# One full-float32 P·V per head in column tiles, and 1/sum through HBM, in a decoder of 16 attention items

### Which function is being tuned?

```python
# L0: cross attention, 16 heads of 64, no mask, no 1/sqrt(d)
normed = x * rsqrt(mean(x**2) + 1e-6) * norm_w
q, k, v = split_heads(normed @ wq), split_heads(ctx @ wk), split_heads(ctx @ wv)
x = x + merge(softmax(q @ k.T) @ v) @ wo
# L1: self attention (mask S x S), cross attention (mask over keys), FFN; 16 heads of 32, biases
x = layernorm(x + mha(x, x, tgt_mask));  x = layernorm(x + mha(x, ctx, src_mask))
return layernorm(x + relu(x @ w1.T + b1) @ w2.T + b2)
```

### What does the change do?

P·V is one float32 product: v is copied once from its bank into `values` (VectorE), the transposed probabilities once into one of 7 buffers of `pT` (ScalarE, or VectorE for the 36 heads written u in the plan). `attend` runs once for 128 output rows (2 heads of 64 or 4 of 32), with each head's result at its own partitions of one bank. The merge by ScalarE and VectorE, GpSimd's spreading and its zeroing of windows are gone. The row sums of an item are turned by one transpose, inverted by VectorE, written to HBM and read back broadcast over the rows of each head; VectorE multiplies them in as it takes the output from its bank. The plan is new throughout.

```diff
@@ the plan, two stretches of it
-s35 m7.1 a31 t32 nv7 t33
-s36 k9a e35 out7 k9b e36
-s37 t34 e37 a32 zero1.0 a33 wo7.0
-s38 wo7.1 t35
-s39 e38 t36 e39 inv8 a34 zero1.1 v9a
-s40 v9b
-s41 e40 t37 a35 a36 sa1.0 sa1.1
+s35 q9b k9a e35 m7
+s36 k9b out7 e36 u34 v9a
+s37 v9b e37
+s38 t35 wo7.0 u36 +wo4 e38
+s39 wo7.1 e39 t37
+s40 p8.0 nv8 e40 sa1.0 sa1.1
+s41 res.sa0 t38 e41
...
@@ sync
+                elif e[0] == "job" and e[1][0] == "nv":
+                    i = e[1][1]
+                    heads = HU[ITEMS[i][0]]
+                    sp.wait_ge(s_job_done, JOB[e[1]] + 1)
+                    if i >= 2:
+                        sp.wait_ge(s_inv_rep[i % 2], 32 * (i // 2))
+                    sp.dma_start(bounce[i % 2, 0:heads].rearrange("h (t q) -> t h q", t=TB),
+                                 inv_row[turned_rows(i), :]).then_inc(s_bounce[i % 2], 16)
+                elif e[0] == "rep":
...
+                    sp.wait_ge(s_bounce[i % 2], 16 * (i // 2 + 1))
+                    wait_from(sp, s_scaled, i - 1)
+                    for c in range(CU):
+                        rows_of = bounce[i % 2, c * per:(c + 1) * per].unsqueeze(1).to_broadcast([per, d, S])
+                        sp.dma_start(inv_rep[:, i % 2, c, :], rows_of).then_inc(s_inv_rep[i % 2], 16)
@@ tensor
                 elif kind == "nv":
-                    pe.wait_ge(s_inv_rep, i + 1)
-                    mm = transposes(bank, [inv_rep[:, t * S + c * P:t * S + (c + 1) * P] for c in range(CU) for t in range(TB)])
+                    pe.wait_ge(s_exp, TB * G0[i + 1])
...
+                    mm = transposes(bank, [turned_columns(i)])
...
-            def attend(g):
...
-                for n in range(2):
-                    pe.wait_ge(s_pT_lo if n else s_pT_hi, g + 1)
-                    for kb in range(TB):
-                        mm = pe.matmul(out_ps[c][:, side * S:(side + 1) * S], v_windows(i)[:, kb, j * P:(j + 1) * P],
-                                       pT[n][:, g % 2, kb, :], start=r % 64 == 0 and kb == 0 and n == 0,
-                                       stop=(r + d) % 64 == 0 and kb == TB - 1 and n == 1)
+            def attend(i, c):
+                d = HEAD[ITEMS[i][0]]
+                per = P // d
+                first = G0[i] + c * per
+                if c == 0:
+                    pe.wait_ge(s_job_done, JOB[("v", i)] + 1)
+                    wait_from(pe, s_scaled, i - 1)
+                for g in range(first, first + per):
+                    wait_copied(pe, g)
+                for kb in range(TB):
+                    for j in range(per):
+                        at = c * P + j * d
+                        mm = pe.matmul(out_ps[i % 2][j * d:(j + 1) * d, c * S:(c + 1) * S],
+                                       values[:, i % 2, kb, at:at + d], pT[:, (first + j) % NPT, kb, :],
+                                       start=kb == 0, stop=kb == TB - 1)
                 mm.then_inc(s_pv, 1)
@@ vector (and, for the heads written t, scalar)
-            def probsT_lo(g):
-                dve.wait_ge(s_pT_hi, g + 1)
-                dve.tensor_tensor(pT[1][:, g % 2, :, :], two(probsT_ps[g % 2]), pT[0][:, g % 2, :, :],
-                                  ALU.subtract).then_inc(s_pT_lo, 1)
-
-            def merge(i, c):
...
+            def scale_output(i):
+                dve.wait_ge(s_pv, CU * (i + 1))
+                dve.wait_ge(s_inv_rep[i % 2], 32 * (i // 2 + 1))
+                dve.tensor_tensor(o_sum[:, :, :], two(out_ps[i % 2]), inv_rep[:, i % 2, :, :], ALU.mult).then_inc(s_scaled, 1)
+
+            def copy_probsT(g):
+                dve.wait_ge(s_probsT, g + 1)
+                wait_pT_free(dve, g)
+                dve.tensor_copy(pT[:, g % NPT, :, :], two(probsT_ps[g % 2])).then_inc(s_pT_dve, 1)
```

More of the change, by code:

```diff
@@ L29 @@
 MASKED = -1e30
+SUMS = 16
 RSQRT_SEED = float(0x5F3759DF)
@@ L131 @@
[L131 to L146, removed]
@@ L195 @@
-y13
-y14 ln4.rsqrt ln4.scale ln5.stats res.ffn1 ln5.center ln5.rsqrt ln5.scale
-y15
+f0 *cT0 +k0 +q0 f1 rms0 f2 k0a *xT0 k0b *v0 sumsq0 q0a f3 q0b *xT1 v0a v0b +cT1
+s0 rms1 *k1 q1a e0
+s1 sumsq1 q1b e1 *q1 k1a t0 k1b t1
+s2
+s3 v1a v1b p0.0 *k2 e2 u2 e3 nv0 t3 e4
+s4 p0.1 rep0 e5
+s5 +wo0 k2a k2b
+s6 *v2
+s7 q2a +v1 q2b t4 k3a e6 k3b v2a +wo1 e7 m0 v2b
+s8 t5 nv1
+s9 q3a out0 +q2 e8 q3b t6 +q3 e9 v3a u7 v3b p1.0 p1.1
+s10 e10 t8 rep1 k4a
+s11 k4b u9 e11 wo0.0 +k3 u10
+s12 m1 u11 q4a
+s13 e12 q4b e13 nv2 rep2 u12 p2.0 p2.1
@@ new lines @@
+s14 wo0.1 out1 +v3 q5a
+s15 e14 q5b t13 wo1.0 e15 wo1.1 v4a m2 e16 u14 v4b nv3
+s16 e17
+s17 k5a t15 out2 k5b u16
+s18 +wo2 p3.0 p3.1 rep3 k6a k6b
+s19 u17 wo2.0 wo2.1 u18 e18 m3
+s20
+s21 e19 nv4 e20 v5a t19 v5b e21 out3 t20 p4.0 *k4
+s22 u21 rep4 wo3.0 e22
+s23 e23 q6a q6b +wo3 m4 wo3.1 u22 +q4 p4.1 out4
+s24 t23 e24
+s25 e25 v6a v6b wo4.0 nv5 p5.0 p5.1
+s26 wo4.1
+s27 q7a m5 q7b e26 out5 rep5 k7a e27 u24 k7b +v4 wo5.0 u25
+s28 u26
+s29 +q5 v7a v7b e28 wo5.1 +cT2.0 p6.0 e29 sa0.0 sa0.1
+s30 t27 t28 nv6 k8a k8b rep6 e30 q8a q8b
@@ new lines @@
+s31 t29 m6 v8a out6 p6.1 p7.0 mask.sa0 v8b wo6.0
+s32 nv7 +v5 e31 u30 u31 wo6.1
+s33 e32 rep7 t32 q9a +k5 e33
+s34 p7.1 u33 e34
+s35 q9b k9a e35 m7
[5 more added lines that the diff above has]
+s41 res.sa0 t38 e41
+s42 u39 q10a u40 e42 q10b
+s43 k10a m8 rep8 +wo5 p8.1
+s44 e43 out8 k10b t41 t42
+s45 wo8.0 u43 e44 e45 +q6
+s46 t44
+s47 u45 wo8.1 p9.0 nv9 mask.sa1 rep9
+s48 e46 u46 e47 q11a e48 +k6
+s49 t47 e49 q11b v10a *q7 e50 u48 v10b p9.1
@@ new lines @@
+s50 k11a m9
+s51 out9 k11b
+s52 e51 t49 e52 e53 u50 wo9.0
+s53 wo9.1 t51 e54 e55 ln0.stats t52 v11a
+s54
+s55 ln0.center v11b ln0.rsqrt k12a
+s56 +v6
+s57 ln0.scale u53 e56 k12b e57 t54 nv10 p10.0 u55
+s58 ca0.0 t56
+s59 e58 ca0.1 rep10 t57 p10.1
+s60 e59 *v7 q12a e60
+s61 t58 m10 q12b
+s62 res.sa1 e61 out10 e62 u59 v12a u60 v12b +k7 e63 wo10.0 e64
+s63 u61 u62 wo10.1 p11.0 mask.ca0 nv11
+s64 k13a t63
+s65 k13b u64 rep11 q13a e65
+s66 p11.1
+s67 e66 m11 t65 q13b v13a out11 e67 v13b +wo6
+s68
+s69 +cT2.1 e68 wo11.0 wo11.1 t66 ln1.stats t67
@@ new lines @@
+s70 e69 t68 e70 p12.0 ln1.center
+s71 k14a e71 ln1.rsqrt res.ca0
+s72 u69 e72 ln1.scale k14b nv12 t70 t71 rep12
+s73 +wo7 u72 ca1.0 ca1.1
+s74 p12.1 q14a
+s75 u73 e73
+s76 e74 e75 m12 q14b
+s77 out12 v14a e76 u74 v14b u75 e77
+s78 t76
+s79 e78 e79 wo12.0 t77 p13.0 res.ca1 mask.ca1 u78 nv13 e80 rep13
+s80
+s81 wo12.1 u79 e81 *w1.1 k15a +w1.0 t80
+s82 +w2.0
+s83 m13 p13.1 e82 k15b out13 q15a
+s84 e83 q15b t81 wo13.0 e84 e85 t82 e86
+s85
+s86 wo13.1 t83 ln2.stats
+s87 ln2.center v15a ln2.rsqrt t84 v15b
@@ new lines @@
+s88
+s89 e87 nv14 rep14 +w1.3 t85 ln2.scale e88 t86 p14.0 u87 e89
+s90 t88 ffn0.0 ffn0.1 e90 +w2.1
+s91 e91 p14.1 +w2.2 u89
+s92 e92 t90 h0a u91 m14
+s93 out14 h0b e93 t92 e94 p15.0
+s94 wo14.0 u93
+s95 h1a *w1.2 e95 *w2.7 h1b u94 +w1.6 h2a h2b nv15 *w2.3 t95
+y0 h3a h3b m15 rep15 +w1.5 out15 wo14.1 +w1.4 p15.1
+y1
+y2 res.ffn0 wo15.0 *w2.5 *w1.7 wo15.1 h4a *w2.4 h4b
+y3 +w2.6 h5a h5b
+y4 h6a
+y5 ln3.stats ln3.center h6b ln3.rsqrt h7a ln3.scale h7b
+y6 ffn1.0 ffn1.1
+y7 ln4.stats ln4.center h8a h8b h9a ln4.rsqrt h9b h10a
@@ L198 @@
+y8 h10b ln4.scale h11a h11b h12a h12b h13a
+y9 h13b
+y10 h14a
+y11 h14b h15a
+y12 h15b ln5.stats ln5.center ln5.rsqrt
+y13
+y14
+y15 ln5.scale res.ffn1
 """
 LAYER_NAME = {"sa": SA, "ca": CA, "ffn": FFN}
-HEAD_STAGES = {"s": "scores", "e": "exp", "t": "tr", "a": "att", "f": "fill"}
+HEAD_STAGES = {"s": "scores", "e": "exp", "t": "tr", "u": "tr", "f": "fill"}
 def entry(token):
@@ L226, in entry @@
         return ("res", LAYER_NAME[part[:-1]], int(part[-1]))
+    if kind == "p":
+        return ("att", int(n), int(part))
     if kind == "m":
-        return ("merge", int(n), int(part))
-    if kind == "zero":
-        return ("zero", int(n), int(part))
+        return ("scale", int(n))
     if kind == "mask":
@@ L243 @@
 for _n, _name in enumerate(JOBS):
-    JOB_HI[_name] = sum(x[0] not in ("wo", "nv") for x in JOBS[:_n + 1])
+    JOB_HI[_name] = sum(x[0] not in ("wo", "nv", "v") for x in JOBS[:_n + 1])
 PIECES = [e[1] for e in SCHEDULE if e[0] == "piece"]
@@ L248 @@
 WARM_UP = 40
+NPT = 7
+PT_DVE = {int(token[1:]) for token in PLAN.split() if token[0] == "u"}
 DVE_LO = {entry(token)[1] for token in PLAN.split() if token[0] == "*"}
@@ L267, in lo_count, with group_of @@
     return sum(2 if x in SPLIT else 1 for x in mine[:mine.index(name)]) + (half + 1 if name in SPLIT else 1)
+COPIED = [sum((n in PT_DVE) == (g in PT_DVE) for n in range(g + 1)) for g in range(NH)]
+def group_of(g):
+    i = item_of(g)
+    return CU * i + (g - G0[i]) * HEAD[ITEMS[i][0]] // P
 def pack_row_groups(layer):
@@ L325, with decoder @@
 NCOL = COL_B1 + F // P
-def decoder(nc, x, acts, w, cols, rows, mask_k, mask_qk, out):
+def decoder(nc, x, acts, w, cols, rows, mask_k, mask_qk, bounce, out):
     with ExitStack() as ctx:
@@ L342, in decoder @@
         S_W = 2 * PIECE
-        V_AT = 4 * S_W
-        V_W = {layer: HU[layer] * P for layer in HEAD}
```

(103 more changed lines are left out.)

202 lines of the change are left out of this document (38 added, 164 removed).

### Where does the old version spend its time?

One profiled execution on the slowest core, in us unless ns is written; L12 is line 12 of the kernel. 1 busy time (PEld: TensorE's weight loads), 2 busy tenths in 40 slices (PEclk: granted clock), 3 DMA queues, 4 the chain that ended last, 5 costly groups with the idle time before them and its releaser, 6 DMA issues.

```text
span 432.6 us, 9127 instructions; the slowest of 8 cores (430.4 to 432.6 us)
## 1 busy us (share of the span) xinstructions
PE 420.7 (97%) x3190; PEld 394.9 (91%) x3190; DVE 331.3 (77%) x776; ACT 303.0 (70%) x778; POOL 124.2 (29%) x165
## 2 busy tenths in 40 slices
PE   8999999999999999999999999999999999999994
PEld 8899999999998999999999999889889889899893
DVE  2798877787978888888999799989998665545036
ACT  3689686579675688798878886989799754232240
POOL 0236222003010435044071075314472422505000
PEclk9999999999999999999999999999999999999999
DMA  7935321340411076516560639046570641000001
GB/s 205 317 113 170 123 98 50 111 152 8 148 48 51 11 185 190 130 48 155 179 170 0 148 100 253 3 118 176 120 215 34 196 145 50 0 2 2 0 34 64
DMA packets 18173, 46.75 MB, mean 108 GB/s; under 512 B 2768, under 2 KB 3792, under 8 KB 18128
## 3 DMA queue, kind: packets, MB, share of 16 engines
q1 hardware_dynamic: 18128, 46.17, 36.9%
HBM read 32.53 MB, written 1.05 MB: 78 GB/s over the span
## 4 chain that ended last, share of the span: by engine, by line
PE 80%; DVE 10%; DMA 4%; issue 2%; SPq 2%; ACT 2%; DVEq 0%; ACTq 0%
PE job L286 47%; PE out L838 8%; PE probsT L821 7%; PE scores L286 5%; PE probsT L286 5%; PE scores L789 3%; PE scores L811 2%; DMA rows_sb<-in_acts 2%; PE job L664 2%; DVE scores L1220 2%; DVE pT_lo L1233 2%; DMA pack<-nat 2%; SPq L647 1%; DVE nat L1165 1%; ACT probs L974 1%
## 5 line engine op out<-in xcount | busy, mean ns | idle before, releaser
L286 PE MATMUL job<-region,ring 128*128 128x256 f32 x960 | 125.8, 285 | 1.1 <-DVE region L1044 0.9
L286 PEld LDWEIGHTS job<-region,ring 128*128 128x128 f32 x960 | 118.6, 191 | 2.4 <-DVE region L1044 1.1
L1054 POOL TENSOR_TENSOR ring<-stage,ring 128x1024 fp32r<-128x1024 f32 x25 | 60.2, 2419 | 69.5 <-ACT ring L910 69.4
L1233 DVE TENSOR_TENSOR pT_lo<-probsT,pT_hi 128x512 fp32r<-128x512 f32 x96 | 64.8, 682 | 8.4 <-ACT pT_hi L982 7.6
L982 ACT ACTIVATE pT_hi<-probsT 128x512 fp32r<-128x512 f32 x96 | 56.7, 600 | 16.3 <-PE probsT L821 8.3
L974 ACT ACTIVATE probs<-scores,neg_max 128x256 f32<-128x256 f32 x128 | 59.4, 475 | 6.3 <-DVE neg_max L1220 4.4
L821 PE MATMUL probsT<-ident,probs 128*128 128x128 f32 x384 | 56.3, 273 | 0.0
L1092 POOL COPY inv_rep<-inv_sum 128x512 f32<-128x512 f32 x16 | 12.8, 797 | 137.9 <-DVE inv_sum L1229 117.9
L1220 DVE CUSTOM_DVE_ANT_0 scores<-scores,mask_add 128x256 f32<-128x256 f32 x128 | 51.4, 441 | 0.1
L286 PE MATMUL job<-ring,region 128*128 128x256 f32 x384 | 51.2, 285 | 0.0
L286 PEld LDWEIGHTS job<-ring,region 128*128 128x128 f32 x384 | 47.7, 191 | 0.6 <-DVE nat L1165 0.2
(11 more groups left out here) (148 smaller groups left out, 738.8 us busy)
## 6 DMA issues: line engine op xcount, KB each, us to landing
stage<-in_w SPq DMA_DIRECT2D x47, 512.0 KB, 3.9
pack<-nat SPq DMA_DIRECT2D x96, 128.0 KB, 2.4
rows_sb<-in_rows SPq DMA_DIRECT2D x3, 768.0 KB, 7.0
stage<-in_acts SPq DMA_DIRECT2D x4, 512.0 KB, 4.8
rows_sb<-in_acts SPq DMA_DIRECT2D x2, 512.0 KB, 11.6
x<-in_x SPq DMA_DIRECT2D x2, 512.0 KB, 12.2
out<-x SPq DMA_DIRECT2D x3, 256.0 KB, 2.0
rows_sb<-in_w SPq DMA_DIRECT2D x1, 512.0 KB, 10.5
```

Source lines behind the costliest of these rows:

```text
L286: mm = pe.matmul(out, lhs[a], rhs[b], start=first and n == 0, stop=last and n == 2)
L1054: ins = eng.tensor_tensor(lo[:, rest], raw[:, rest], hi[:, rest], ALU.subtract)
L1233: dve.tensor_tensor(pT[1][:, g % 2, :, :], two(probsT_ps[g % 2]), pT[0][:, g % 2, :, :], ALU.subtract).then_inc(s_pT_lo, 1)
```

### How long did it take before?

| | before |
|---|---|
| time, median of 3 | 434.5 us |
| profiled execution: its span | 432.6 us (cores 430.4 to 432.6) |
| PE busy (matmul), instructions | 420.7 us, 97%, x3190 |
| PE weight load busy | 394.9 us, 91% |
| VectorE busy | 331.3 us, 77%, x776 |
| ScalarE busy | 303.0 us, 70%, x778 |
| GpSimd busy | 124.2 us, 29%, x165 |
| granted TensorE clock, mean of the cores | 0.996 to 0.999 |
| chain that ended last | PE 80%, DVE 10%, DMA 4%, ACT 2% |

### Did it help?

Slower: a run takes 6.5% more time than it did.

The changed kernel takes 462.6 us (median of 4 runs, 462.22 to 463.33) where the kernel before takes 434.5: the ratio is 1.065, 95% interval 1.0634 to 1.0666, so it is 28 us slower. The forecast was 389 us.

A forecast was written before the change was run, and what follows sets the result against it. The prediction took TensorE to bound the kernel in attention: 434.5 - 80 - 7 + 40 = 387 us, plus 2 us for the HBM round trip, gives 389 us, 8 times in 10 between 370 and 415.

The forecast's parts named there:

- 7 us of transposes: On TensorE, three of the four transposes for each item's reciprocals go: three quarters of 9.6 us, so 7 us.
- The round trip adds 2 us, since other heads cover it: Between an item's last exp and its wo job, reciprocals pass through HBM; other heads cover most, leaving an estimated 2 us.
- the sign: Whether the whole kernel gets faster or slower: chances 0.84 of faster, 0.03 of no difference, 0.13 of slower.
- TensorE loses 80 us of P·V: The 384 float32r P·V matmuls go, whose two groups hold 41.2 and 38.8 us, 80 us together.
- The new P·V costs 40 us: In attention, 64 rounds of side-by-side float32 column tiles cost 34 us, plus 6 us for filling and emptying the array.
- the rival that the prediction named, tiles in series: Float32 column tiles in P·V do not overlap: 192 matmuls cost 101 us, time about 449 us; slower had chance 0.13.
- TensorE bounds the kernel, so its saved time is the kernel's: In mid self and cross attention TensorE, busy 48.07 of 50 us, is the bound; its savings are subtracted from 434.5 us.
- VectorE is relieved and no longer paces the heads: In attention VectorE loses 64.8 us of lo parts and the merges, gains 36 copies, some 25 us, and should stop pacing.

### Why was the prediction wrong?

It forecast 389 us by a sum: 80 us of P·V and 7 us of transposes go, 40 us of column-tiled P·V and 2 us of the HBM round trip come. The measured time was 462.6 us, 74 us more. Of these, 28 us are what two repairs give back, of the read back from HBM and of a collision between two engines, and the other 46 us are a saving that never came: with both repairs the kernel took 434.6 us and not 389.

**The main cause of the slowdown** is the round trip of the reciprocals through HBM. With only the read back cut into one transfer for each head, everything else as changed, the kernel took 442.3 us, 20.3 of the 28 us; with the scaling fed by a constant so that it waited for no transfer, 439.0 us. The second cause is a collision of VectorE and GpSimd at the layer norms: with it taken away as well the kernel took 434.6 us, ratio to before 1.0007 (0.9986 to 1.0027), another 7.7 us. The two together are all of the loss against the kernel before.

Step by step:

- *The round trip adds 2 us, since other heads cover it.* Wrong, and the largest part of the loss: cutting the read back anew alone gave back 20.3 us, where the whole trip had been put at 2. It did not turn the sign alone, as the kernel with this repair still took 442.3 us. Other heads' work was there, but behind the wait: VectorE, in order, stood 32.5 us at the multiplication by the reciprocals, and with it the copies and splits that TensorE needed next. From the issue of the read back to the multiplication it was 4.9 to 10.8 us in the items where VectorE waited for it, while a weight piece, four times the bytes of one such transfer, lands in about 4 us. Its access pattern is [2 or 4 heads, 64 or 32 copies, 256], and the transfer engines were busy for 1 tenth (some 48 GB/s) with 2 outermost and for 2 tenths (some 97 GB/s) with 4. With 64 or 32 outermost the transfers landed in 2.4 us at the median. The Trainium skill, *DMA: Bandwidth & Descriptors*, section *Why a DMA increments its semaphore by 16 and not by 1*, says that a transfer is spread over the largest number of engines up to 16 that divides the slowest dimension of both patterns. By that rule a leading dimension of 2 keeps a transfer on two engines, and one of 4 on four; the trace agrees, with 48 and 97 GB/s.
- *TensorE loses 80 us of P·V.* The term was mis-sized. The 80 us are a group's busy time, which counts the tail of each pair that already runs under the next group's matmuls; so busy time divided by the count, 208 ns, is not what one matmul adds. The starts say what a pair holds. On TensorE before:

```profile
241.26 0.40 PE L838 MATMUL out<-pT_hi,region 128*128 128x256 f32 x2
241.50 0.40 PE L838 MATMUL out<-pT_lo,region 128*128 128x256 f32 x2
241.74 0.63 PE L286 MATMUL job<-ring,oT_hi 128*128 128x512 f32 x2
```

  Two matmuls each 0.24 us, so 0.48 us for a head, and 46 us for 96 heads; with the hand-overs 51 us by the starts over the whole trace. The same after, for two heads of 64 and for four heads of 32:

```profile
123.72 1.08 PE L876 MATMUL out<-pT,values 128*64 128x256 f32 x8
124.73 0.99 PE L827 MATMUL scores<-pack 64*128 64x256 f32 x12
```

```profile
340.86 1.07 PE L876 MATMUL out<-pT,values 128*32 128x256 f32 x16
341.86 0.66 PE L860 MATMUL probsT<-narrow,probs 128*128 128x128 f32 x4
```

  1.0 us for each group of 128 rows: 0.5 us for a head of 64, nothing gained on 0.48, and 0.25 us for a head of 32, half. The Trainium skill, *Perfetto Trace Analysis*, section *Identifying the Most-Contended Engine*, says that the busy share of matmuls is not a good measure of how close a kernel is to roofline, because they are pipelined. Here the busy time of a small group overstates what the group holds, 80 us against 51.
- *The new P·V costs 40 us.* Nearly right: 32 groups at 1.0 us, 34 us by the starts. The tiles do run side by side (the four tiles of 32 columns take no longer than the two of 64), so the rival that the prediction named, tiles in series, is not what happened, although its 449 us was nearer to the measured time.
- *TensorE bounds the kernel, so its saved time is the kernel's.* Wrong, on both sides of the change. In the kernel before, 192 of 384 P·V matmuls less gave 8.0 us, though the starts priced them at 25 us and P·V's own time by the starts fell by 21. In the repaired kernel half of the new P·V less gave about 1 us. With P·V at 51 us before and some 32 us after, TensorE was given back 19 us, and 5 more by the transposes, and the kernel none of it. That TensorE was busy for 48 of 50 us in the middle of attention, beside VectorE at 46.5, did not show that its time was the kernel's. The sum should have asked what waits end last in a head's chain through VectorE.
- *VectorE is relieved and no longer paces the heads.* It was relieved (331 to 288 us busy), though it copies for 46 heads and not for 36, 31.0 us and not 25. But it stayed the engine that TensorE waits for: it released 22 of the 35.6 us of TensorE's idle, now through its order more than through its load.
- *Nothing was said of the clock.* Before, TensorE had hardly a gap and kept 2.4 GHz but for the end (0.94 from 405 to 440 us on the slowest core). After, the slowest core's mean of 0.958 is 39 us of 461 at 1.2 GHz (0.042 x 2 x 461), and the low stretches follow the gaps: after the gap of 3.63 us up to 146.73 the granted clock was 0.50 from 147 to 150 us, which is 1.2 GHz. What that cost can only be estimated. Core 7 of the same run, at 0.977, took 451.5 us, and core 6, at 0.958, took 460.7; of these 9.2 us, 4.7 are idle (30.9 against 35.6), which leaves 4.5 us for 18 us more at half clock, and so some 10 us for the 39. If all work in those 39 us had run at half speed, it would be 20. The clock is hardly a cause apart from the two: with both repaired it is at 0.984 to 0.999. It made each us of gap cost more than one.

The account of the slowest core, worked out from the above: P·V gives 14 to 17 us, the 48 transposes fewer some 5 (an estimate, at 0.11 us each), idle takes 30, the clock an estimated 10 to 20. That comes to 18 to 31 us, beside the 28.1 us between the spans, so it does not contradict the measurement but is too wide to confirm each part.

**The collision.** VectorE's scaling in a layer norm reads two tensors in SBUF; beside a large GpSimd operation it lasted 2.9 us in place of 0.75. In the new order GpSimd's next hi/lo split and residual stand ready just when it begins. With GpSimd held until the scaling is done, all ten last 0.75 us. The Trainium skill, *SBUF — State Buffer*, section *Who interferes with whom*, says that a VectorE instruction with two SBUF inputs contends with a GpSimd instruction that reads SBUF, and calls their shared pair of ports an exclusive lock; the trace agrees, with 5.68 us for two scalings beside 2.38 + 2.79 us of GpSimd. In the kernel before one centering was hit in the same way (2884 ns at most), and the mean of its ten scalings was 743 ns.

What stays open: why the repaired kernel, with some 19 us less of P·V on TensorE, only equals the one before. Its idle is still 17.5 us against 5.6, VectorE still waits 17.0 us for the read back, and TensorE's gaps right behind that wait come to 7.9 us. So part of the round trip's price is still in it; whether a better order of steps, or a trip that does not go through HBM, would turn the saving into time was not tried.

### What carries over to other kernels?

A result that goes through HBM and is awaited by an in-order engine costs that engine's whole queue, not its own latency: put the consumer late (not tried here), and give a broadcast a long outermost dimension, so that more transfer engines share it, but count the issues: where an item needed eight, 3.6 to 4.9 us together, almost nothing of the wait was gained. Price a matmul group by the starts of its neighbours and not by its busy time, and check with half of it left out whether its time is the kernel's: here 21 us of TensorE were worth 8. When an engine off the path gets freer or a plan is re-ordered, look for two-input VectorE operations that now meet a large GpSimd operation.

### What did the runs show of the hardware?

- A float32 matmul of 256 columns appears as two records in the trace; a round of two or four of them in separate column tiles holds TensorE for 0.5 us, against 0.12 us for a float32r matmul of the same 256 columns over the full array. That is four times: against a hi/lo pair of float32r (0.24 us for a head and key block) a round of two heads gained nothing, 0.5 against 0.48 us, and a round of four gained half.
- 256 rows of 1 KB, read from HBM in two transfers whose outermost dimension is 2, landed 8.8 us after the issue; cut into four transfers with 64 outermost, 4.6 us after the first issue, at some 0.6 us of issue each.
- The reciprocal over 8 or 16 partitions by 128 elements takes 953 ns on VectorE (15.2 us for the 16). The one over 128 partitions by 8 or 16 elements took 222 ns: turning the row sums first made the operation longer, with 128 elements in each partition in place of 8 or 16.
- After TensorE had stood idle for 3.63 us (143.10 to 146.73 us) the granted clock was 0.50 of full, 1.2 GHz, from 147 to 150 us, with TensorE busy all the time, and 1.00 again from 153 us.
- A VectorE operation with two inputs in SBUF, 0.75 us alone, lasted 2.8 to 2.9 us beside a GpSimd operation of 2.4 to 2.8 us on SBUF.
